# A loop over 14 middle batches becomes a loop over 7 pairs of batches, on every engine of a masked-attention kernel

**Profiler page.** One profiled execution on the slowest core, in us unless ns is written; L12 is line 12 of the kernel. 1 busy time (PEld: TensorE's weight loads), 2 busy tenths in 40 slices (PEclk: granted clock), 3 DMA queues, 4 the chain that ended last, 5 costly groups with the idle time before them and its releaser, 6 DMA issues.

```text
span 4170.7 us, 77847 instructions
## 1 busy us (share of the span) xinstructions
PE 4072.4 (98%) x22528; PEld 3342.5 (80%) x22528; DVE 3133.8 (75%) x5128; ACT 3124.5 (75%) x5642; POOL 1287.4 (31%) x1665
## 2 busy tenths in 40 slices
PE   7999999999999999999999999999999999999999
PEld 6888888888787887878878788788887888878887
DVE  6877868778687786777867777776877768777677
ACT  5877868778687786867868688676886868868687
POOL 4223332333323333223333233332333323323222
PEclk9999999999999999999999999999999999999999
DMA  5221212212222221222212122121221212212111
GB/s 177 74 71 57 82 50 74 66 57 84 62 60 67 66 77 59 61 65 77 66 59 74 52 77 67 59 79 47 77 67 59 81 45 77 76 50 84 46 51 31
DMA packets 219597, 282.56 MB, mean 68 GB/s; under 512 B 12304, under 2 KB 143376, under 8 KB 210576
## 3 DMA queue, kind: packets, MB, share of 16 engines
q1 hardware_dynamic: 219152, 277.14, 22.1%
HBM read 172.23 MB, written 37.75 MB: 50 GB/s over the span
## 4 chain that ended last, share of the span: by engine, by line
PE 82%; issue 6%; DVE 6%; ACT 4%; POOL 1%; DMA 1%; DVEq 0%; ACTq 0%; SPq 0%; POOLq 0%
PE T L525 18%; PE misc L483 17%; PE S L513 9%; PE O L544 9%; PE S L514 9%; PE O L537 9%; PE misc L496 8%; DVE pT L805 3%; PE misc L552 2%; ACT probs L650 2%; ACT pT L642 2%; PE misc L462 1%; DVE S L799 1%; DVE qA L781 1%; ACT qA L673 1%
## 5 line engine op out<-in xcount | busy, mean ns | idle before, releaser
L805 DVE TENSOR_TENSOR pT<-T,pT 128x512 fp32r<-128x512 f32 x2048 | 1406.4, 689 | 792.7 <-ACT pT L642 773.4
L642 ACT CAST pT<-T 128x512 fp32r<-128x512 f32 x2048 | 1196.8, 590 | 603.3 <-PE T L525 514.5
L525 PEld LDWEIGHTS T<-ident,probs 128*128 128x128 f32 x8192 | 1009.1, 140 | 323.8 <-DVE pT L805 41.8
L525 PE MATMUL T<-ident,probs 128*128 128x128 f32 x8192 | 1229.7, 272 | 34.3 <-DVE pT L805 33.9
L799 DVE CUSTOM_DVE_ANT_0 S<-S,mask 128x1024 f32<-128x1024 f32 x1024 | 1254.3, 1225 | 9.7 <-issue 4.9
L650 ACT ACTIVATE probs<-S,negmax 128x1024 f32<-128x1024 f32 x1024 | 1151.3, 1124 | 7.9 <-DVE negmax L799 4.7
L544 PE MATMUL O<-pT,vs 128*64 128x512 f32 x2048 | 975.3, 476 | 0.2 <-DVE pT L805 0.2
L537 PE MATMUL O<-pT,vs 128*128 128x512 f32 x2048 | 817.7, 399 | 12.8 <-issue 12.8
L483 PE MATMUL misc<-hT,wqk 128*128 128x512 f32 x3036 | 779.1, 392 | 0.0
L483 PEld LDWEIGHTS misc<-hT,wqk 128*128 128x128 f32 x3036 | 570.4, 188 | 123.7
L400 POOL TENSOR_TENSOR yparts<-yparts 128x256 f32<-128x256 f32 x256 | 188.4, 736 | 1056.5 <-ACT yparts L633 1056.5
(11 more groups left out here) (70 smaller groups left out, 3849.1 us busy)
## 6 DMA issues: line engine op xcount, KB each, us to landing
wqk<-wqk_split SPq DMA_DIRECT2D x63, 1024.0 KB, 7.1
xln<-in_x SPq DMA_DIRECT2D x240, 256.0 KB, 3.8
xres<-in_x SPq DMA_DIRECT2D x66, 512.0 KB, 3.7
kA<-kA SPq DMA_DIRECT2D x128, 256.0 KB, 3.2
kB<-kB SPq DMA_DIRECT2D x128, 256.0 KB, 3.7
out<-xres SPq DMA_DIRECT2D x64, 512.0 KB, 3.2
probs<-in_adj SPq DMA_DIRECT2D x4, 1024.0 KB, 5.0
wqk_split<-vs SPq DMA_DIRECT2D x3, 1024.0 KB, 10.9
```

The costliest lines, as they stand in the source:

```text
L525: mm = pe.transpose(T[:, u % 2, i * P:(i + 1) * P], probs[:, (GB * g + i) % RING, j * P:(j + 1) * P], ident[:])
L642: act.copy(pT[:, u % PT, 0, :], T[:, u % 2, :]).then_inc(p_hi, 1)
L805: dve.tensor_tensor(pT[:, u % PT, 1, :], T[:, u % 2, :], pT[:, u % PT, 0, :].bitcast(F32), ALU.subtract).then_inc(p_lo, 1)
```

**Old kernel.**

| | before |
|---|---|
| time, median of 3 runs | 4175.82 us (4171.5 to 4179.15) |
| time of the profiled execution | 4172.77 us |
| its span | 4170.7 us |
| PE busy | 4072.4 us, 98% |
| DVE busy | 3133.8 us, 75% |
| ACT busy | 3124.5 us, 75% |
| POOL busy | 1287.4 us, 31% |
| granted TensorE clock | 0.999 |
| instruction queues (DMA) | 3.56 MB and 1.87 MB, 0.5% of 16 engines |

**Computes.**

```python
h = jnp.maximum(_layernorm(x, axis=-1), 0.0)            # x: (16, 1024, 512)
q = (h @ Wq + bq).reshape(b, n, H, HD)
k = (h @ Wk + bk).reshape(b, n, H, HD)
v = (h @ Wv + bv).reshape(b, n, H, HD)
scores = jnp.einsum('bihd,bjhd->bhij', q, k) / jnp.sqrt(jnp.float32(HD))
mask = jnp.where(adj == 0, jnp.float32(-1000000000.0), jnp.float32(0.0))
weights = jax.nn.softmax(scores + mask[None, None, :, :], axis=-1)
out = jnp.einsum('bhij,bjhd->bihd', weights, v)
return x + out.reshape(b, n, H * HD)
```

**Change tried.** On each of the five engine queues (SyncE, GpSimd, TensorE, ScalarE, VectorE) the loop over b = 1 to 14 becomes a loop over two = 0 to 6 whose body holds the unrolled code of a batch twice, for b = 2 two + 1 and b = 2 two + 2. The order of the work, its sizes and its semaphores stay as they are. The core of the diff, for TensorE; the other four queues have the same edit:

```diff
             body(0, first=True)
-            with pe.Fori(1, B - 1) as b:
-                body(b)
+            with pe.Fori(0, B // 2 - 1) as two:
+                body(2 * two + 1)
+                body(2 * two + 2)
             body(B - 1, last=True)
```

More of the change, by code:

```diff
@@ L333, in _ @@
             body(0, first=True)
-            with sp.Fori(1, B - 1) as b:
-                body(b)
+            with sp.Fori(0, B // 2 - 1) as two:
+                body(2 * two + 1)
+                body(2 * two + 2)
             body(B - 1, last=True)
@@ L447, in _ @@
             body(0, first=True)
-            with gp.Fori(1, B - 1) as b:
-                body(b)
+            with gp.Fori(0, B // 2 - 1) as two:
+                body(2 * two + 1)
+                body(2 * two + 2)
             body(B - 1, last=True)
@@ L747, in _ @@
             body(0, first=True)
-            with act.Fori(1, B - 1) as b:
-                body(b)
+            with act.Fori(0, B // 2 - 1) as two:
+                body(2 * two + 1)
+                body(2 * two + 2)
             body(B - 1, last=True)
@@ L878, in _ @@
             body(0, first=True)
-            with dve.Fori(1, B - 1) as b:
-                body(b)
+            with dve.Fori(0, B // 2 - 1) as two:
+                body(2 * two + 1)
+                body(2 * two + 2)
             body(B - 1, last=True)
```

**Outcome.** The kernel needs nearly the same time, 0.28% less.

| | before | after |
|---|---|---|
| time, median (runs) | 4174.7 us (9) | 4162.16 us (9) |
| lowest and highest run | 4171.05 to 4179.15 us | 4160.9 to 4164.47 us |
| profiled execution, span | 4172.77, 4170.7 us | 4162.12, 4160.3 us |
| PE busy | 4072.4 us | 4071.7 us |
| DVE, ACT, POOL busy | 3133.8, 3124.5, 1287.4 us | 3134.4, 3124.3, 1287.5 us |

The ratio after/before is 0.9972, 95% interval 0.9963 to 0.9981: faster by 12.5 us, with 8 to 15 us inside the interval. No engine does less work; TensorE's idle time went.

What follows compares the result with a forecast made beforehand. TensorE was taken to bound the middle batches. From 4175.8 us, seven jumps at 1.26 us took off 8.8 us, giving 4167.0 us; 1 us for register work made 4168 us, 8 times in 10 between 4160 and 4178 us.

Steps and rivals of the forecast that it cites:

- TensorE bounds the middle batches, so what leaves its queue comes off the end.: Middle batches: in one of 258.10 us TensorE is busy 253.91 us, so time removed from its queue shortens the run.
- One jump costs 0.98 + 0.17 + 0.11 = 1.26 us, seven cost 8.8 us.: TensorE's loop jump: 0.98 us idle before L537, 0.17 us lost overlap, 0.11 us later successor; seven fewer save 8.8 us.
- The jumps of the other queues lie in their slack.: Queues other than TensorE's: VectorE and ScalarE are busy 194.91 and 194.58 us of 258.10 us, so removed jumps hide there.
- Allow 1 us for register work between the bodies.: Between paired bodies: awaited counts from 2*two+1 and 2*two+2 may add register work; 1 us allowed, giving 4168 us.
- The strongest way to the other side: Remaining jumps and seams: register work or longer fetch makes 13 places cost 2.5 us each, 4192 us; slower given 0.12.
- the sum: Whole kernel: 4175.8 - 8.8 = 4167.0 us, 0.21% less; with 1 us allowed for register work, 4168 us.
- the base: Whole kernel: the time before the change from which the forecast subtracts, 4175.8 us.

**Why the prediction was right, and why the gain was larger than it said.**

**The main cause of the outcome: seven jumps fewer in TensorE's queue.** The loop over single batches jumps back 13 times, the loop over pairs 6 times. In front of the first matmul of a body TensorE sat idle for 12.8 us in 13 places before and 5.6 us in 6 places after. In six traces with 52 such jumps one costs TensorE 1.31 us (0.82 to 1.53 us of late start, 1.19 us on average, and 0.12 us of lost overlap), so seven are worth 9.2 us of the 12.5 us measured (4174.7 to 4162.16 us, ratio 0.9972, interval 0.9963 to 0.9981). With TensorE's loop alone paired the kernel took 4164.2 us against 4174.35 us; with seven bodies in a row on every queue, which leaves one jump, 4156.48 us.

**TensorE bounds the middle batches, so what leaves its queue comes off the end.** Right. TensorE's busy time did not move (4072.4 and 4071.7 us), nor its waits for VectorE's pT (33.9 us in 96 pieces, both times); the idle time for issue went and the span with it.

**"One jump costs 0.98 + 0.17 + 0.11 = 1.26 us, seven cost 8.8 us."** Right. It was read from the matmul that follows the gap, not from the gap alone; the 0.98 us of idle time by itself would have given 6.9 us. The traces give 1.31 us.

**The jumps of the other queues lie in their slack.** Right for the change as it was made, and only nearly so in general. Where only TensorE was paired, VectorE kept its own jumps at TensorE's seams: VectorE sat idle 2.4 us at each of 7, and TensorE stopped 0.26 us for it, together 1.8 us. Where both jump at the same place this stays under TensorE's own gap: with all queues but TensorE's paired, TensorE started 1.20 us late at the 6 jumps that it shared with the others and 1.21 us late at the 7 where it jumped alone. That kernel took 4171.78 us against 4174.35 us, ratio 0.9993 with an interval of 0.9984 to 1.0002, which settles neither nothing nor 2.6 us.

**Allow 1 us for register work between the bodies.** Wrong, by 1 us. At a seam between two bodies the last step of a body (from its last contraction to the next body's first) takes 3.84 to 3.87 us, as at the end of the last pass, and the matmuls go on with their usual step of 0.23 us.

**The strongest way to the other side, dearer jumps and seams with a body twice as long,** did not come: a jump's late start was 1.14 to 1.29 us on average with one batch in TensorE's body, 1.09 and 1.15 us with two and 1.28 us (a single jump) with seven.

**What the jump is.** At each of the 52 jumps the branch instruction that is taken stands in TensorE's queue for 3.66 us; a 16 KB packet of the instruction queue q8 starts 1.06 us after it, takes 1.17 us, and the queue's next instruction starts 1.51 us after it lands. The branch that is not taken, at the end of the last pass, takes 0.083 us. Of the 3.7 us the matmuls feel 1.31 us, because TensorE's queue runs ahead of them. The Trainium skill, "Runtime: NRT & Kernel Launch", section "Instruction fetch mechanics", says that instructions are fetched ahead in sequence in 16 KiB blocks, and that a taken branch to a target outside the two blocks held must wait for a DMA fetch. The trace agrees: 16 KB packets on q8, and the stall only at the branch. At 6 of the 12 seams with seven bodies in a row a 16 KB packet arrived at the same place and the matmuls went on without a gap, as a block fetched ahead would let them. The Trainium skill's "Advanced Engine Details and Errata", section "Control Flow Timing", puts a compare-and-branch at about 108 ns. The trace has 83 ns for the branch that is not taken and 3.66 us for one that is. That waiting for the fetch makes the gap is an inference from this order of events; no run here took the fetch away and left the jump.

**The step that was mis-sized is the sum.** It said 7.8 us less and 12.5 us were measured, so the likeliest time of 4168 us was 5.8 us too high. Of these, 1.1 us are the base (4175.82 us from three runs, 4174.7 us from nine), 1.0 us is the allowance for register work, 0.4 us the price of the jumps, and 3.3 us stood in no term. That the time still fell into the range from 4160 to 4178 us, 2.2 us above its lower end, is owed to the width of the range and to no term. In the two traces compared here the part beyond the jumps is one event of the kernel before: TensorE waited 2.1 us for a normalised x tile, its granted clock fell behind that (0.70 and 0.82 over two stretches of 3.5 us), and 2.6 us were lost. It did not recur in a second trace of the same kernel. The trace after entered its loop 1.6 us later instead, with a stretch of lower clock in the start-up; so did both other traces of kernels in which the loops of the queues other than TensorE's were lengthened, and none of the three in which they were not. The times differ from run to run: the kernel before ran between 4171.05 and 4179.15 us, the one after between 4160.9 and 4164.47 us. Part of that spread goes with the clock. Of 27 further runs of the kernel before, 6 had a granted clock of 0.998 over the span and took 4176.8 us on average, 20 had 0.999 and took 4174.0 us; none of the 9 runs of the kernel after and the 5 with seven bodies was below 0.999, and of the 11 with TensorE's loop alone paired one was. The lowest runs of the two differ by 10.2 us, and the lowest with seven bodies in a row (4155.06 us) lies 16.0 us under the lowest of the kernel before, close to the 9.2 us and 15.7 us of 7 and 12 jumps. That fewer jumps make late x tiles rarer is not borne out: TensorE's waits for them are 10.6 and 7.2 us in the two traces with all queues at 13 jumps, 8.4 us with all at 6 and 7.6 us with all at 1. Whether fewer jumps make stretches of lower clock rarer, or the other 3.3 us are chance, stays open.

**What to carry to other kernels.**

A loop's jump back held the queues of TensorE and VectorE for 3.7 and 2.8 us here, and it counts on the engine that bounds the kernel, as far as its queue has not run ahead: look for idle time with no semaphore behind it in front of the body's first instruction, multiply by the jumps removed, and add the overlap lost around the gap (0.98 us of idle time was 1.26 us of time in the trace before, and 1.31 us over all traces). Unroll all queues at the same places, so that the jumps of the others fall under the jump that cannot be avoided: VectorE's jumps at TensorE's seven seams cost 1.8 us here. The seams cost nothing here with two and with seven bodies in a row, so the gain goes with the number of jumps and is small where a pass is long: 1.31 us in 258 us.

**What the runs showed of the hardware that was not expected.**

- A jump holds an engine's queue far longer than the engine's idle time shows. On TensorE the queue stood for 3.7 us and the engine was idle for 0.9 to 1.1 us; on VectorE 2.77 to 2.95 us pass from the branch to the queue's next instruction in the kernel where only TensorE was paired, and where nothing covered it the engine was idle for 2.4 us. A branch that is not taken took TensorE's queue 0.083 us.
- The price of one and the same jump varies: 0.82 to 1.53 us of late start, and 12.8 or 14.7 us of idle time for the same 13 jumps in two traces of one kernel.
- An idle stretch of 2.1 us on TensorE was followed by a lower granted clock (0.70 and 0.82), and wait and slower clock together cost 2.6 us. One of 2.00 us in the start-up of the same kernel was not followed by a lower clock, one of 2.10 us at the same place in the kernel after was (0.66 from 58 to 68 us). A lower clock in that stretch (0.66, 0.66 and 0.83) and a loop entry 1.6 to 2.0 us later stood in the three traces in which the loops of SyncE, GpSimd, ScalarE and VectorE were lengthened, and in none of the other three. What links the two is not shown.
